# A gated two-layer block with routed experts: expert rows scattered to (choice, token) order, logits and token table with swapped matmul operands, arrays laid out by partition

**Trace summary.** One profiled execution on the slowest core, in us unless ns is written; L12 is line 12 of the kernel. 1 busy time (PEld: TensorE's weight loads), 2 busy tenths in 40 slices (PEclk: granted clock), 3 DMA queues, 4 the chain that ended last, 5 costly groups with the idle time before them and its releaser, 6 DMA issues. The chain is left out here.

```text
span 1481.3 us, 21051 instructions
## 1 busy us (share of the span) xinstructions
PE 1320.4 (89%) x6912; PEld 787.6 (53%) x6913; DVE 856.9 (58%) x1683; ACT 480.7 (32%) x1325; POOL 79.8 (5%) x88
## 2 busy tenths in 40 slices
PE   5989978988786899998999799979997999999976
PEld 1454634635544545554555455545554945777732
DVE  5878986998873915681558236742567173222235
ACT  4434224223124234432334234423442210344410
POOL 0000000000000000000000000000000001332244
PEclk9989999989897999998999899989999595999999
DMA  7313062050417030010000000010000912455555
GB/s 263 105 47 97 22 126 73 19 106 23 84 20 263 25 95 1 1 29 15 0 0 21 22 0 0 0 43 0 0 0 20 387 48 85 136 166 167 149 183 193
DMA packets 58440, 112.44 MB, mean 76 GB/s; under 512 B 6272, under 2 KB 27136, under 8 KB 57856
## 3 DMA queue, kind: packets, MB, share of 16 engines
q1 hardware_dynamic: 36544, 63.28, 14.5%
q10 hardware_dynamic: 15424, 27.27, 5.5%
q0 software_dynamic: 6400, 20.98, 5.1%
HBM read 71.53 MB, written 31.59 MB: 70 GB/s over the span
## 5 line engine op out<-in xcount | busy, mean ns | idle before, releaser
L973 PE MATMUL big_ps<-wo_sb,ot 128*128 128x512 f32 (+1 forms) x408 | 176.4, 570 | 7.6 <-DVE ot L1085 7.6
L930 ACT ACTIVATE probs<-s_ps,npeak 128x128 f32<-128x128 f32 x256 | 91.6, 362 | 270.3 <-PE p_ps L1017 230.5
L964 PE MATMUL big_ps<-ht,wq_sb 128*128 128x512 f32 x384 | 171.4, 592 | 0.0
L595 DVE TENSOR_TENSOR prod<-q_sb,k_sb 128x2048 f32<-128x2048 f32 x64 | 142.3, 2286 | 20.4 <-PE s_ps L479 14.7
L609 DVE TENSOR_TENSOR prod<-S,v_h 128x2048 f32<-128x2048 f32 x64 | 141.9, 2284 | 11.6 <-PE o_ps L496 7.6
L496 PE MATMUL o_ps<-prod,ident 64*64 64x256 f32 x2048 | 123.4, 396 | 20.8 <-issue 11.0
L1062 DVE TENSOR_REDUCE npeak<-s_ps 128x2 f32<-128x256 f32 x128 | 54.4, 425 | 110.2 <-PE s_ps L1005 106.3
L496 PEld LDWEIGHTS o_ps<-prod,ident 64*64 64x64 f32 x2048 | 80.5, 140 | 64.5 <-issue 21.9
L964 PEld LDWEIGHTS big_ps<-ht,wq_sb 128*128 128x128 f32 x384 | 70.1, 190 | 74.7 <-issue 74.7
L973 PEld LDWEIGHTS big_ps<-wo_sb,ot 128*128 128x128 f32 x408 | 72.4, 190 | 70.4 <-issue 65.8
L1083 DVE COPY ot<-o_ps 96x192 f32<-96x192 f32 x128 | 44.5, 348 | 88.4 <-PE o_ps L1024 88.1
(11 more groups left out here) (236 smaller groups left out, 1972.2 us busy)
## 6 DMA issues: line engine op xcount, KB each, us to landing
wr<-in_w_routed ACTq DMA_DIRECT2D x4, 3072.0 KB, 12.6
y_rows<-y_sb SPq DMA_DIRECT2D x48, 256.0 KB, 2.0
back<-o_sb SPq DMA_DIRECT2D x20, 256.0 KB, 5.8
v_h<-padded SPq DMA_DIRECT2D x8, 544.0 KB, 7.0
padded<-v_sb SPq DMA_DIRECT2D x16, 264.0 KB, 2.7
cond<-in_ctx ACTq DMA_DIRECT2D x16, 256.0 KB, 2.8
ct<-in_ctx_t ACTq DMA_DIRECT2D x16, 256.0 KB, 2.7
out<-X SPq DMA_DIRECT2D x16, 256.0 KB, 3.2
```

What stands on the lines that cost most here:

```text
L595: nc.vector.tensor_tensor(prod[:, job % SLOTS, :].rearrange("p (w t) -> p w t", w=WQ), q_sb[:, s, :].unsqueeze(1).to_broadcast([P, WQ, DIM ...
L930: nc.scalar.activation(probs[:, u % 3, g2, :], s_ps[u % 2][:, g2 * P:(g2 + 1) * P], ACT.Exp, bias=npeak[:, u % 3, g2:g2 + 1], accum_out=to ...
L964: last = nc.tensor.matmul(ps[:, :], wq_sb[:, c, (a * HC + k) * P:(a * HC + k + 1) * P], ht[:, c, :, :], start=(c == 0), stop=(c == CH - 1))
L973: last = nc.tensor.matmul(ps[:, part], ot[:, a % 2, c, k * P:(k + 1) * P], wo_sb[:, a * HC + c, part], start=(c == 0), stop=(c == HC - 1))
```

**Old kernel.**

- median of 3 runs: 1480.2 us (1478.22 to 1480.84)
- profiled execution: 1483.07 us, span of its instructions 1481.3 us
- PE busy: 1320.4 us (89%)
- DVE busy: 856.9 us (58%)
- ACT busy: 480.7 us (32%)
- POOL busy: 79.8 us (5%)
- mean granted TensorE clock: 0.933 of full
- DMA: 112.44 MB, 76 GB/s on average

**Reference program.**

```python
logits = xt @ router_w + router_b                      # 2048 x 16
scores = softmax(logits) + router_bias
# keep 2 of 4 groups of experts, then the 2 best experts: idx, vals
def step(y, p):
    w1, b1, w2, b2, w3, b3, ge = p
    h = silu(xt @ w1 + b1) * (xt @ w2 + b2)
    return (y + ge[:, None] * (h @ w3 + b3), None)     # 16 experts
z = silu(xt @ sw1 + sb1) * (xt @ sw2 + sb2) @ sw3 + sb3   # the shared expert
x = x + tanh(g) * (y + z)
```

**Modification.**

1. **Logits.** `rw_sb` (16 columns) becomes the stationary operand and `xt` of four tiles (512 columns) streams: the result is 16 x 512. ACT copies it to SBUF in two halves, PE turns it back by four small transposes, DVE adds the bias as before.
2. **`xn_rows`.** One write for four tiles, with 8 KB together per partition: row p\*16+t instead of t\*128+p. `x` and `out` have their partition first as well; token numbers follow.
3. **DVE in `route`.** `hidden(0)` goes behind the picks, `hidden(3)` ahead of the end of the table.
4. **Table.** `in_tile` (48 columns) becomes stationary, `in_lane` (128 columns) streams; the result is 48 x 128. ACT copies it, PE turns it, and seven small DVE operations, of which two only prepare, make `tok_of` and `dst_of`: for every slot the row (choice, token) to which its result goes, with a row of its own for each empty slot.
5. **Expert results.** POOL scatters `y_sb` to `z_rows` by `dst_of`, in turn with the gathers, instead of SP's stores; no gather is left after the loop. When all has landed SP loads `z_rows` with eight plain transfers of 1 MB into the place of the expert weights.
6. **Tail.** DVE's list has `hidden(0)` first and `add(1)` last; `out` leaves in eight writes of two tiles.

```diff
-            for n in range(T):
-                sp.wait_ge(xn_ready, n + 1)
-                sp.dma_start(xn_rows[n * P:(n + 1) * P, :], xn[n % 8]).then_inc(rows_out[n % 8], 16)
+            rows = xn_rows.rearrange("(p t) d -> p t d", t=T)
+            for q in range(T // 4):
+                sp.wait_ge(xn_ready, 4 * q + 4)
+                sp.dma_start(rows[:, 4 * q:4 * q + 4, :], (xh, xg)[q % 2][:]).then_inc(rows_out[q % 2], 16)
...
+            def take_logits(q):
+                act.wait_ge(lt_done, q + 1)
+                if q >= 2:
+                    act.wait_ge(logits_done, q - 1)
+                for h in range(2):
+                    copied = nc.scalar.copy(lt_half(q)[h], lt_ps[q % 2][0:E, 2 * P * h:2 * P * h + 2 * P])
+                copied.then_inc(lt_ready, 1)
...
+                if n >= 4 and n % 4 == 0:
+                    take_logits(n // 4 - 1)
...
+            act.wait_ge(lanes_read, T)
+            nc.scalar.copy(turned_ids, tab_ps).then_inc(tab_taken, 1)
             take_gates(1)
...
+                if n >= 4 and n % 4 == 0:
+                    q = n // 4 - 1
+                    pe.wait_ge(xt_ready, 4 * q + 4)
...
                     for c in range(CH):
-                        last = nc.tensor.matmul(l_ps[m // 4 % 2][:, m % 4 * E:(m % 4 + 1) * E], xt[:, m // 4, c, m % 4 * P:(m % 4 + 1) * P],
-                                                rw_sb[:, c, :], start=(c == 0), stop=(c == CH - 1))
+                        last = nc.tensor.matmul(lt_ps[q % 2][0:E, :], rw_sb[:, c, :], xt[:, q, c, :],
+                                                start=(c == 0), stop=(c == CH - 1))
+                    last.then_inc(lt_done, 1)
+                if n >= 5 and n % 4 == 1:
+                    q = n // 4 - 1
+                    pe.wait_ge(lt_ready, q + 1)
...
+                    for j in range(4):
+                        last = nc.tensor.transpose(l_ps[q % 2][:, j * E:(j + 1) * E],
+                                                   lt_half(q)[j // 2][:, j % 2 * P:j % 2 * P + P], ident[0:E, 0:E])
...
-                    last = nc.tensor.matmul(tab_ps, in_lane[:, i % 2, j, :], in_tile[:, k, t, :],
+                    last = nc.tensor.matmul(tab_ps, in_tile[:, k, t, :], in_lane[:, i % 2, j, :],
...
             up(3)
+            pe.wait_ge(tab_taken, 1)
+            nc.tensor.transpose(ids_ps, turned_ids, ident[0:MAX_TILES, 0:MAX_TILES]).then_inc(tab_turned, 1)
...
-            hidden(0)
             pick(gtop[:], gwork[:], gamong[:], top[:], row["order_g"], EGROUPS)
...
             V.tensor_tensor(among[:], best1[:], best2[:], ALU.add).then_inc(picks_ready, 1)
+            hidden(0)
             hidden(1)
...
-            dve.wait_ge(lanes_read, T)
-            V.tensor_copy(tok_of[:], tab_ps).then_inc(tok_ready, 1)
             hidden(3)
+            own.done(V.tensor_scalar(starts[:, 0:1], ids[:, 0, 0:1], 3.0, float(2 * T * P - 3), ALU.mult, ALU.add))
+            own.mark(V.tensor_scalar(padding, row["tile"], starts[:, 0:1], None, ALU.add))
+            dve.wait_ge(tab_turned, 1)
+            own.done(V.tensor_scalar(code, ids_ps, float(T * P), -float(T * P), ALU.is_gt, ALU.mult))
+            own.done(V.scalar_tensor_tensor(code, ids_ps, -1.0, code, ALU.add, ALU.add))
+            V.tensor_scalar(tok_of[:], code, 0.0, None, ALU.max).then_inc(tok_ready, 1)
+            own.done(V.scalar_tensor_tensor(padding, ids_ps, 0.0, padding, ALU.is_equal, ALU.mult))
+            own.mark(V.scalar_tensor_tensor(dst_of[:], ids_ps, -1.0, padding, ALU.add, ALU.max))
             add(0)
...
-                    sp.dma_start(y_rows[bass.ds((r * 4 + s) * P, P), :], y_sb[:, s, :]).then_inc(y_out[s], 16)
...
+            for s in range(4):
+                sp.wait_ge(y_out[s], 16 * (MAX_TILES // 4))
+            sp.wait_ge(down_done, MAX_TILES)
+            parts = z_rows[0:2 * TILES * P].rearrange("(k p t) d -> p k t d", k=2, p=P)
+            for j in range(TILES // 2):
+                sp.dma_start(z[:, :, 2 * j:2 * j + 2, :], parts[:, :, 2 * j:2 * j + 2, :]).then_inc(z_in[j], 16)
+            for j in range(TILES // 2):
+                if j < TILES // 2 - 2:
+                    sp.wait_ge(combined, 4 * j + 4)
+                else:
+                    sp.wait_ge(s_added, 8 - 2 * (TILES // 2 - 1 - j))
+                sp.dma_start(out[:, 2 * j:2 * j + 2, :], X[:, 2 * j:2 * j + 2, :]).then_inc(stored, 16)
...
-                nc.gpsimd.indirect_dma_start(back[m % FAR], None, y_rows,
-                                             bass.IndirectOffsetOnAxis(ap=slot_of[:, k, n:n + 1], axis=0))\
-                    .then_inc(backed[m % FAR], 16)
+            for j in range(MAX_TILES + 4):
+                if j + DEEP < MAX_TILES:
+                    i = j + DEEP
+                    pool.wait_ge(turned, j + 1)
...
+                if j >= 4:
+                    i = j - 4
+                    pool.wait_ge(y_ready, i + 1)
+                    nc.gpsimd.indirect_dma_start(z_rows, bass.IndirectOffsetOnAxis(ap=dst_of[:, i:i + 1], axis=0),
+                                                 y_sb[:, i % 4, :], None).then_inc(y_out[i % 4], 16)
...
             def combine(n):
-                for m in (2 * n, 2 * n + 1):
+                dve.wait_ge(z_in[n // 2], 16)
...
+            hidden(0)
             combine(0)
             combine(1)
-            hidden(0)
...
             hidden(1)
+            for n in range(2, 6):
+                combine(n)
             add(0)
...
+            for n in range(6, 10):
+                combine(n)
             hidden(2)
+            for n in range(10, 13):
+                combine(n)
             hidden(3)
+            for n in range(13, TILES):
+                combine(n)
+            dve.wait_ge(combined, 2 * TILES)
             add(1)
```

More of the change, by code:

```diff
@@ L225, in load_x @@
             def load_x(first, last, part):
-                sp.dma_start(X[:, first:last, :], x[first:last].rearrange("t p d -> p t d")).then_inc(x_in[part], 16)
+                sp.dma_start(X[:, first:last, :], x[:, first:last, :]).then_inc(x_in[part], 16)
             load_x(0, 1, 0)
@@ L1099, in _, with route @@
                 own.mark(nc.vector.bn_aggr(mv[:, t, :], bn[:, t, :]))
-def route(nc, X, tg, ident, bn, mv, rstd, wr, te, slot_of, tok_of, gs, gates, xn_rows, consts, const_in, wr_in, xt, xg,
+def route(nc, X, tg, ident, bn, mv, rstd, wr, te, dst_of, tok_of, gs, gates, xn_rows, consts, const_in, wr_in, xt, xg,
           gathered, b_sb, b_in, b_here):
@@ L1169, in _ @@
             pool.wait_ge(tok_ready, 1)
-            for k in range(8):
-                pool.wait_ge(rows_out[k], 16 * (T // 8))
+            for k in range(2):
+                pool.wait_ge(rows_out[k], 32)
             for i in range(4):
@@ L1191, in _ @@
                                ab[n % 4][:, :].rearrange("p (c t) -> p c t", c=CH)).then_inc(xt_ready, 1)
+                if n >= 4 and n % 4 == 0:
+                    take_logits(n // 4 - 1)
+            take_logits(T // 4 - 1)
             act.wait_ge(shifted, 1)
             nc.scalar.activation(work[:], work[:], ACT.Exp).then_inc(exp_done, 1)
-            for k in range(4):
-                act.wait_ge(rows_out[k], 16 * (T // 8))
+            act.wait_ge(rows_out[0], 32)
             def silu(k):
@@ L1221, in _ @@
             pe.wait_ge(const_in, 96)
-            for n in range(T + 1):
+            for n in range(T + 2):
                 if n < T:
@@ L1407, in _ @@
             own.done(V.tensor_copy(part[:, 1, :], part_u[:, 1, :]))
-            for k in range(4, 8):
-                dve.wait_ge(rows_out[k], 16 * (T // 8))
+            dve.wait_ge(rows_out[1], 32)
             flat_tile = in_tile.rearrange("p k t i -> p (k t) i")
@@ L1436, in _, with routed @@
             add(1)
-def routed(nc, X, out, tg, ident, wr, te, slot_of, tok_of, gs, gates, xn_rows, y_rows, consts, xt, xg, gathered, b_sb, b_here):
+def routed(nc, X, out, tg, ident, wr, te, dst_of, tok_of, gs, gates, xn_rows, z_rows, consts, xt, xg, gathered, b_sb, b_here):
     stack = ExitStack()
@@ L1461, in routed @@
         y_sb = sb("y_sb", [P, 4, DIM])
-        back = [xt[:, s // 4, s % 4, :] for s in range(FAR)]
+        z = wr[:].rearrange("p e n -> p (e n)")[:, 0:2 * TILES * DIM].rearrange("p (k t d) -> p k t d", k=2, t=TILES)
         t_ps, u_ps, ht_ps, y_ps = banks("t5_ps"), banks("u5_ps"), banks("ht5_ps"), banks("y5_ps")
@@ L1470, in routed @@
         y_out = [sem(f"y_out{s}") for s in range(4)]
-        backed = [sem(f"backed{s}") for s in range(FAR)]
+        z_in = [sem(f"z_in{s}") for s in range(TILES // 2)]
         combined, stored = sem("combined"), sem("stored")
@@ L1497, in _ @@
+            sp.wait_ge(stored, 16 * (TILES // 2))
         @block.gpsimd
         def _(pool):
-            for i in range(DEEP, MAX_TILES):
-                pool.wait_ge(turned, i - DEEP + 1)
-                nc.gpsimd.indirect_dma_start(xg[:, i % DEEP, :], None, xn_rows,
```

(17 more changed lines are left out.)

72 lines of the change are left out of this document (29 added, 43 removed).

**After the run.** The kernel now needs 2.3% less time.

The changed kernel takes **1446.8 us** (median of 4 runs, 1445.64 to 1447.97) beside 1480.5 of the kernel before (4 runs, 1478.22 to 1485.82): ratio 0.977, 95% interval 0.974 to 0.980, so it is faster. Predicted were 1441.9, within 1434 to 1463. The profiled execution of the changed kernel took 1445.64 us, its span is 1443.8, 37.5 less than before. One execution of the kernel of experiment 5, which took 2712.3 us, is left out of the ratio there.

What follows compares the result with a forecast made beforehand. PE was taken to bound routing and table, saturated at 1.2 GHz, and the loop; in the tail it waits. 9.4 + 3.3 + 11.6 + 0.9 + 0 + 13.1 = 38.3 us off 1480.2 gave 1441.9, range 1434 to 1463.

Steps and rivals of the forecast that it cites:

- Logits: Routing, first transpose to up(0): 30.1 us instead of 39.5 at mostly full clock, gain 9.4; at half rate a loss of 5.9.
- Rival one: Clock stays at 0.50 in stages with narrow weights: one stage slow 1458 us, chance 0.18; both 1475, chance 0.12.
- Picks: Routing, up(0) to the count matmuls: 14.1 us instead of 17.5, with hidden(0) behind the picks; gain 3.3.
- Table: First fill to the end of up(3): 14.1 us instead of 25.9 at full clock, gain 11.6; at half rate -2.
- the price of a pair of fills: Table stage: eight records at the transposes' 0.11 us each make 0.88 us.
- End of the table: Before the loop: down starts 1.6 us later behind small DVE operations but runs at full rate; gain 0.9.
- At full rate 7.0: End of the table: down takes 16 x 0.44 = 7.0 us instead of 9.61.
- Loop: Expert loop: PE sets the 3.13 us step, so POOL's added scatters cost 0; upper bound 60 us.
- rival two: POOL bounds the loop once a scatter takes over 1.58 us, up to 1502 us; chance 0.06, slower than now 0.04.
- Tail: Last up(0) to the end, with plain loads and DVE's new order: gain 13.1 of 64.9 us.
- rival three: Tail: plain loads come late, about half its gain, 1448 us; no separate chance, included in the 0.60 main case.
- Layouts: Longer runs of x and four writes of xn_rows lie off the path: nothing counted, 0.3 us either way.

Runs made afterwards that it cites:

- experiment 5: Kernel before with only x and out laid out partition first; ratio 0.999 (0.998 to 1.001).
- experiment 1: Kernel before with its old operands in logits and table, each record streaming longer by a broadcast of rw_sb and in_tile; 1450.8 us, ratio 0.978.
- experiment 6: Changed kernel with swapped operands kept but all weights 128 columns wide; 1441.9 us, ratio 0.972.
- Experiment 7: Changed kernel with add(0) ahead of the table's seven small DVE operations instead of behind them; 1443.3 us, ratio 0.974.
- Experiment 8: Changed kernel with every expert result scattered a second time, to a DRAM array nothing reads; 1475.5 us, ratio 0.992.
- experiment 2: Kernel before with the changed kernel's DVE order in the tail, gathers back kept; 1480.5 us, ratio 0.997.
- experiment 3: Changed kernel with the old DVE order in the tail, scatters and plain loads kept; 1456.3 us, ratio 0.981.

**Why the prediction was right, step by step.**

The time came 4.9 us above the predicted one, and 4.1 of that is no term of the sum. The prediction set its sum against a profiled execution 2.9 above the median; the profiled execution of the changed kernel lay 1.2 below its own. Between the two profiled executions the gain is 37.4, against 38.3 predicted, of which 1.5 is chance ahead of the routing. So the stages gave 36.0, and luck has a part in that: the logits gave 1.5 more than worked out, the table and its end 3.6 less. The terms by themselves:

- **Logits**, 9.4 predicted, 10.9 measured. Right in its cause: the clock, not the loads, as experiment 1 shows. The clock rose at 1148.4, at the start of the first group and not in its middle, and a group took 6.49 where the sum has 27.1/4 = 6.8. Rival one fell in this stage: beside 16-column weights and with all those transposes the windows show 1.00. Moreover PE had done nothing but transposes from 1143.76 to 1148.19, and the clock rose 0.2 us behind them; in the kernels of experiments 6 and 7 it rose 0.2 and 0.3 us behind the same transposes. The Trainium skill, "TensorE: Matmul & The Clock Gate", Part 4 (PE-mode transpose), says that transpose-mode work does not count as PE being busy in the same way. This trace speaks against that.
- **Picks**, 3.3 and 3.6: right, and its two causes are told apart in experiment 1.
- **Table**, 11.6 and 9.4: the step that failed is the price of a pair of fills, 0.88 from the transposes' 0.11. A transpose has 128-column weights like its neighbours, and its weight load begins during the stream before (in the loop at 1340.04, a stream from 1339.61). Weights of 48 columns beside others of 128 do not, at 0.31 per period (experiment 6). The same price was right for the padded streams, which gained the 11.6 predicted for the swap. Rival one fell here too. The prediction said that no row shows narrow weights; the kernel before has some, in the window attention: 32 columns of weights at a granted clock of 1.00, in this row of its timeline.

```profile
58.88 3.64 PE L479 MATMUL s_ps<-prod,sel_sb 128*32 128x512 f32 x32
```

- **End of the table**, 0.9 and -0.5: the wait for the small operations was right (1.6 predicted, 1.64 - 0.21 = 1.4 more measured). "At full rate 7.0" was not: that same wait came with a fall of the clock to 0.50, and `down(1)` took 8.80. Experiment 7 shows that the wait was avoidable.
- **Loop**, 0 and 0.5: right. A scatter takes 0.98 us beside a gather's 0.97, and rival two needed 1.58. Experiment 8 shows that the price beyond that point is real.
- **Tail**, 13.1 and 12.3: right in size. The loads came in time (412 GB/s between 1400 and 1420; DVE's first combine waited 0.50 for them), so rival three fell. The prediction worked the tail out as a whole, with no price for the order or for the loads by itself, so its sum does not say that each needs the other. Experiments 2 and 3 show it: 2.6 and 3.3 for them singly.
- **Layouts**, 0: right (experiment 5).

**What to carry to other kernels.**

Where a stage is full, its clock is at 0.50 and short streams stand behind full-width weight loads, first try to lengthen the stream by a broadcast: in this kernel that alone gave 1450.8 instead of 1483.5 us, and more per stage than exchanging the operands. When an order is written out by hand, place each step by the time at which its data land: a new order with the old pace of data, or the new data with the old order, each gave about a quarter of what both gave, and an order fitted to the old pace a little over half.

**What was not expected of the hardware.**

- A weight load of 48 columns behind 128-column ones did not begin beside the stream ahead of it, while one of 128 did (and one of 16 behind others of 16), and the period was 0.31 us longer; the trace names another engine for the idle time.
- After the same wait of 1.63 or 1.64 us the clock fell in three executions with 48-column weights ahead of it (8.80 us for `down(1)` in the changed kernel and in those of experiments 3 and 8) and not in one with 128-column weights (7.10). No run here tells why.
- A scatter of 128 rows of 2 KB to DRAM cost POOL 0.98 us and landed 3.0 us after its issue, a gather of as many rows 0.97 and 3.5.
